# Decoder layer on eight cores: how the first projection's inputs are loaded, in what pieces they are used, and what TensorE does before them

## The edit

The first `win` tile comes in two loads of one chunk each, and the layout of all `win` tiles changes so that a chunk is contiguous. `xt` moves from SyncE's queue to the head of ScalarE's, and the five tables come in one load of 92 KB behind it. `wx` is issued behind the second `win` tile and no longer behind the fourth. The first pair of chunks is split into two parts, and with it go a second wait, a second PSUM bank and one more step in the order of TensorE's work. TensorE runs 16 products of a tile of ones, whose result nobody reads, before it waits for `xt`.

```diff
-CONV_PARTS = [range(0, 2), range(2, 4), range(4, 6), range(6, 7), range(7, 8)]
+CONV_PARTS = [range(0, 1), range(1, 2), range(2, 4), range(4, 6), range(6, 7), range(7, 8)]
-WARM = 4
+WARM_UP, WARM = 16, 4
...
-        cw, cb = sb("cw", [P, DC, TAPS]), sb("cb", [P, DC])
-        bdt, dsk, neg_a = sb("bdt", [P, DC]), sb("dsk", [P, DC]), sb("neg_a", [P, DC, NS])
+        per_channel = sb("per_channel", [P, DC * (TAPS + 3 + NS)])
+        (neg_a, cw, cb, bdt, dsk are slices of it)
...
-        win = sb("win", [P, 2 * PAIRS, KC, 2 * P], F32, win_mem)
+        win = sb("win", [P, 2 * PAIRS, 2, KC, P], F32, win_mem)
...
         def projected(d):
-            return (prep_ps if d == DC - 1 else bank[d // 2])[:, d % 2 * P:(d % 2 + 1) * P]
+            held = att_ps[1] if d == 0 else prep_ps if d == DC - 1 else bank[d // 2]
+            return held[:, d % 2 * P:(d % 2 + 1) * P]
...  (SyncE)
-            load("xt", xt[:, :, :], x_t)
-            for p in range(PAIRS):
-                load(f"win{p}", win[:, p, :, :], w_in[p])
-            load("wx", wx[:, :, :], w_x)
+            load("win0", win[:, 0, 0, :, :], w_in[0][:, 0])
+            load("win0b", win[:, 0, 1, :, :], w_in[0][:, 1])
+            for p in range(1, PAIRS):
+                load(f"win{p}", win[:, p, :, :, :], w_in[p])
+                if p == 1:
+                    load("wx", wx[:, :, :], w_x)
             sp.wait_ge(wdt_zero, 1)
             load("wdt", wdt[0:RK, :], w_dt)
...  (GpSimd)
+            pool.memset(ones[:, :], 1.0).then_inc(ones_set, 1)
             pool.memset(wdt[:, :], 0.0).then_inc(wdt_zero, 1)
             pool.memset(ident[:, :], 0.0)
             pool.memset(two_eyes[:, :], 0.0)
             pool.memset(sel[:, :, :, :], 0.0)
-            pool.memset(ones[:, :], 1.0)
...  (ScalarE)
-            load("cw", cw[:, :, :], conv_w)
-            load("cb", cb[:, :], conv_b)
-            load("bdt", bdt[:, :], b_dt)
-            load("a", neg_a[:, :, :], a_log)
-            load("dsk", dsk[:, :], d_skip)
+            load("xt", xt[:, :, :], x_t)
+            load("per_channel", per_channel[:, :], consts)
...  (TensorE)
-                need(pe, f"win{CONV_PARTS[e][0] // 2}")
+                need(pe, "win0b" if e == 1 else f"win{CONV_PARTS[e][0] // 2}")
...
+            pe.wait_ge(ones_set, 1)
+            for _ in range(WARM_UP):
+                pe.matmul(prep_ps[:, 0:P], ones[:, :], ones[:, :], start=True, stop=True)
             need(pe, "xt")
             project(0)
             project(1)
             project(2)
             ssm(0)
             project(3)
             ssm(1)
             project(4)
             ssm(2)
+            project(5)
+            ssm(3)
             project_gate(0)
-            ssm(3)
             ssm(4)
+            ssm(5)
             project_gate(1)
             project_gate(2)
```

More of the change, by code:

```diff
@@ L85, in out_step, with decoder @@
     return max(NH * BC * (d + 1) - 1 + LAG + OUT_LAG, OUT_FIRST + d)
-def decoder(nc, x_tok, x_t, ctx, ctx_t, w_in, conv_w, conv_b, w_x, w_dt, b_dt, a_log, d_skip, w_out,
+def decoder(nc, x_tok, x_t, ctx, ctx_t, w_in, consts, w_x, w_dt, w_out,
             wq, wk, wv, wo, bo, gain, gate_w, up_w, down_w, gate_s, up_s, down_s, out):
@@ L110, in decoder @@
         eps_ln, eps_rms, tiny = sb("eps_ln", [P, 1]), sb("eps_rms", [P, 1]), sb("tiny", [P, 1])
-        cw, cb = sb("cw", [P, DC, TAPS]), sb("cb", [P, DC])
-        bdt, dsk, neg_a = sb("bdt", [P, DC]), sb("dsk", [P, DC]), sb("neg_a", [P, DC, NS])
+        per_channel = sb("per_channel", [P, DC * (TAPS + 3 + NS)])
+        neg_a = per_channel[:, 0:DC * NS].rearrange("p (d n) -> p d n", d=DC)
+        cw = per_channel[:, DC * NS:DC * (NS + TAPS)].rearrange("p (d t) -> p d t", d=DC)
+        cb, bdt, dsk = [per_channel[:, DC * (NS + TAPS + i):DC * (NS + TAPS + i + 1)] for i in range(3)]
         bo_sb, g8, us_sb = sb("bo_sb", [P, 1]), sb("g8", [P, 1]), sb("us_sb", [P, FC])
@@ L179, in decoder @@
         x2t_ps, norm_ps = [prep_ps, att_ps[0]], [prep_ps, q_ps[2]]
-        names = (["xt", "cw", "cb", "bdt", "dsk", "a", "wx", "wdt", "wk", "wv", "wo", "wq", "bo", "gain", "us", "wout",
+        names = (["xt", "per_channel", "win0b", "wx", "wdt", "wk", "wv", "wo", "wq", "bo", "gain", "us", "wout",
                   "ds", "gs", "x_res", "gw", "uw", "dw", "c_all"] + [f"win{p}" for p in range(2 * PAIRS)]
@@ L191, in need @@
                 engine.wait_ge(landed[n], 16 * parts.get(n, 1))
-        const_step, const_done, wdt_zero = sem("const_step"), sem("const_done"), sem("wdt_zero")
+        const_step, const_done, wdt_zero, ones_set = (
+            sem("const_step"), sem("const_done"), sem("wdt_zero"), sem("ones_set"))
         neg_step, ones_r_done, wk_hi_done, wk_lo_done, g8_done = (
@@ L343, in _ @@
             pool.wait_ge(const_done, 1)
-            need(pool, "dsk")
+            need(pool, "per_channel")
             pool.tensor_tensor(diag_d[:, :, :], ident[:, :].unsqueeze(1).to_broadcast([P, DC, P]),
@@ L455, in silu @@
                 act.activation(xs[:, first:first + n, :], xs[:, first:first + n, :], ACT.Silu).then_inc(xs_done, 1)
-            need(act, "cw", "cb")
+            need(act, "per_channel")
             tap0(0)
@@ L463, in _ @@
             act.preload_act_table_set(LOG_EXP)
-            need(act, "a")
             act.activation(neg_a[:, :, :], neg_a[:, :, :], ACT.Exp).then_inc(neg_step, 1)
@@ L678, in convolve @@
                                                  in1=new, op0=ALU.mult, op1=ALU.add).then_inc(conv_step, 1)
-            need(dve, "cw")
+            need(dve, "per_channel")
             for e in range(len(CONV_PARTS)):
@@ L703, in dt_bounded @@
                 dve.wait_ge(dt_full, e + 1)
-                if e == 0:
-                    need(dve, "bdt")
                 for c, held in enumerate(dt_held(e)):
@@ L968, in project @@
             def project(e):
-                need(pe, f"win{CONV_PARTS[e][0] // 2}")
+                need(pe, "win0b" if e == 1 else f"win{CONV_PARTS[e][0] // 2}")
                 for d in CONV_PARTS[e]:
                     for k in range(KC):
-                        mm = pe.matmul(projected(d), win[:, d // 2, k, d % 2 * P:(d % 2 + 1) * P],
+                        mm = pe.matmul(projected(d), win[:, d // 2, d % 2, k, :],
                                        xt[:, k, :], start=(k == 0), stop=(k == KC - 1))
@@ L987, in project_gate @@
             def project_gate(c):
-                h, pair, col = c // 4, PAIRS + c // 2, c % 2 * P
+                h, pair = c // 4, PAIRS + c // 2
                 if c % 2 == 0:
@@ L992, in project_gate @@
                 for k in range(KC):
-                    mm = pe.matmul(att_ps[h][:, c % 4 * P:(c % 4 + 1) * P], win[:, pair, k, col:col + P], xt[:, k, :],
+                    mm = pe.matmul(att_ps[h][:, c % 4 * P:(c % 4 + 1) * P], win[:, pair, c % 2, k, :], xt[:, k, :],
                                    start=(k == 0), stop=(k == KC - 1))
@@ L1363, in lay_out @@
         "ctx_t": c(ctx.reshape(BC, L, KC, P).transpose(0, 3, 2, 1)),
-        "w_in": c(a["L0_attn_W_in"].reshape(2 * PAIRS, 256, KC, P).transpose(0, 3, 2, 1)),
-        "conv_w": by_part(a["L0_attn_conv_w"]),
-        "conv_b": col(a["L0_attn_conv_b"]),
+        "w_in": c(a["L0_attn_W_in"].reshape(2 * PAIRS, 2, P, KC, P).transpose(0, 4, 1, 3, 2)),
+        "consts": c(np.concatenate([
+            by_part(a["L0_attn_A_log"]).reshape(P, -1), by_part(a["L0_attn_conv_w"]).reshape(P, -1),
+            col(a["L0_attn_conv_b"]), col(a["L0_attn_b_dt"]), col(a["L0_attn_D"])], axis=1)),
         "w_x": by_part(a["L0_attn_W_x"].T),
         "w_dt": c(a["L0_attn_W_dt"].T),
-        "b_dt": col(a["L0_attn_b_dt"]),
-        "a_log": by_part(a["L0_attn_A_log"]),
-        "d_skip": col(a["L0_attn_D"]),
         "w_out": by_part(a["L0_attn_W_out"].T),
```

## The program it belongs to

```python
def _L0_attn_ref(hidden_states, W_in, conv_w, conv_b, W_x, W_dt, b_dt, A_log, D, W_out):
    proj = hidden_states @ W_in.T                       # (b, 64, 512) @ (512, 2048)
    x, gate = (proj[..., :D_IN], proj[..., D_IN:])      # D_IN = 1024
    xpad = jnp.pad(x, ((0, 0), (K - 1, 0), (0, 0)))     # K = 4
    xc = conv_b
    for j in range(K):
        xc = xc + conv_w[:, j] * xpad[:, j:j + L, :]
    x = jax.nn.silu(xc)
    ssm = x @ W_x.T                                     # 64 columns: ts, Bm, Cm
    ts, Bm, Cm = rms_forward of each part
    dt = jax.nn.softplus(ts @ W_dt.T + b_dt)
    A = -jnp.exp(A_log)
    # scan over the 64 steps: state = state * exp(dt A) + dt x B ; y = sum_n state C
    y = ys + x * D
    y = y * jax.nn.silu(gate)
    return y @ W_out.T
...
x = _layernorm(x + _L0_attn_ref(x, ...))
x = _layernorm(x + _L0_xattn_ref(x, ctx, ctx, ...))
x = _layernorm(x + _L0_ffn_ref(x, ...))
```

## Baseline

| quantity | value |
|---|---|
| time, median of 3 runs (lowest to highest) | 170.44 us (170.44 to 171.22) |
| the profiled execution's own time | 170.12 us |
| its span on the slowest core (core 4) | 168.6 us |
| spans of the eight cores | 166.1 to 168.6 us |
| mean granted TensorE clock | 0.969 to 0.973 on seven cores, 0.998 on core 5 |
| busy: TensorE, VectorE, ScalarE, GpSimd | 82%, 65%, 54%, 51% |
| first product of the projection starts | 7.83 us |
| the complete `ssm` is read by VectorE | 21.77 us |
| first scan starts | 30.80 us |

### Profiler output for the unedited kernel

The page is one execution under the profiler, slowest core; times in us unless marked ns, Lnnn a source line. Parts: engine busy times, 40 slices in busy tenths (PEclk is TensorE's granted clock), DMA queues, the critical chain, the costliest instruction groups (busy, mean ns, idle before and its releaser), DMA issues.

```text
span 168.6 us, 3111 instructions; the slowest of 8 cores (166.1 to 168.6 us)
## 1 busy us (share of the span) xinstructions
PE 137.5 (82%) x830; PEld 104.2 (62%) x830; DVE 109.3 (65%) x209; ACT 91.7 (54%) x251; POOL 85.7 (51%) x93
## 2 busy tenths in 40 slices
PE   0199878989783693999999999979996888999960
PEld 0199867869562592873678778514355635889860
DVE  0007836798979998979389990267998454445462
ACT  1114567999999757559655050025768744145521
POOL 7904008979999888989879780202456000000000
PEclk9999999999999789699999999999999999999997
DMA  4999930788907990000000000099999940000001
GB/s 107 208 323 328 293 41 8 257 241 285 268 14 218 269 381 11 0 0 0 4 0 0 0 4 0 7 333 305 325 242 300 354 166 2 4 0 0 0 0 62
DMA packets 7072, 22.58 MB, mean 134 GB/s; under 512 B 3296, under 2 KB 3824, under 8 KB 6032
## 3 DMA queue, kind: packets, MB, share of 16 engines
q1 hardware_dynamic: 5440, 11.28, 23.5%
q0 software_dynamic: 864, 11.01, 20.4%
q10 hardware_dynamic: 752, 0.10, 0.4%
HBM read 22.12 MB, written 0.27 MB: 133 GB/s over the span
## 4 chain that ended last, share of the span: by engine, by line
PE 48%; DVE 15%; issue 13%; ACT 12%; POOL 4%; DMA 4%; DVEq 1%; ACTq 0%; SPq 0%; POOLq 0%
PE bank L1303 7%; PE bank L1061 7%; PE bank L973 5%; PE bank L1035 5%; PE bank L1074 4%; DMA win<-in_w_in 4%; DVE state L741 4%; ACT decay L509 3%; PE bank L1118 3%; PE bank L1326 3%; POOL eq L420 2%; DVE xs L677 1%; PE bank L1109 1%; PE bank L1206 1%; PE bank L1107 1%
## 5 line engine op out<-in xcount | busy, mean ns | idle before, releaser
L509 ACT ACTIVATE decay<-dt,neg_a 128x126 f32<-128x126 f32 x128 | 39.2, 389 | 9.1 <-DVE state L741 9.1
L378 POOL TENSOR_TENSOR prod<-state,c_all 128x512 f32<-128x512 f32 x31 | 40.6, 1325 | 3.9 <-DVE state L741 2.8
L741 DVE TENSOR_TENSOR_SCAN state<-decay,bank 128x512 f32<-128x512 f32 x32 | 37.9, 1208 | 4.6 <-PE bank L1035 4.3
L1061 PE MATMUL bank<-prod,ident 128*128 128x128 f32 x160 | 22.2, 289 | 0.5 <-POOL prod L385 0.5
L1061 PEld LDWEIGHTS bank<-prod,ident 128*128 128x128 f32 x160 | 21.1, 204 | 1.8 <-issue 1.5
L1035 PE MATMUL bank<-diag_hi,du_t 128*128 128x512 f32 x32 | 17.2, 538 | 5.0 <-DVE state L741 4.6
L973 PE MATMUL bank<-xt,win 128*128 128x128 f32 x64 | 10.1, 329 | 7.8 <-DMA win<-in_w_in 7.8
L385 POOL TENSOR_TENSOR prod<-prod 128x512 f32<-128x512 f32 x12 | 15.6, 1296 | 1.7
L677 DVE SCALAR_TENSOR_TENSOR xs<-bank,cw,xs 128x126 f32<-128x126 f32 (+2 forms) x24 | 6.8, 340 | 13.9 <-ACT xs L448 13.5
L973 PEld LDWEIGHTS bank<-xt,win 128*128 128x128 f32 x64 | 9.7, 242 | 7.8 <-issue 7.8
L1035 PE MATMUL bank<-diag_lo,du_t 128*128 128x512 f32 x32 | 12.9, 402 | 0.0
(11 more groups left out here) (165 smaller groups left out, 286.9 us busy)
## 6 DMA issues: line engine op xcount, KB each, us to landing
win<-in_w_in SPq DMA_DIRECT2D x8, 512.0 KB, 12.4
gw<-in_gate_w POOLq DMA_DIRECT2D x2, 1792.0 KB, 12.0
uw<-in_up_w POOLq DMA_DIRECT2D x2, 1792.0 KB, 13.3
dw<-in_down_w POOLq DMA_DIRECT2D x2, 1792.0 KB, 20.4
wout<-in_w_out SPq DMA_DIRECT2D x1, 2048.0 KB, 14.4
c_all<-c_rows SPq DMA_DIRECT2D x1, 1024.0 KB, 6.8
gs_bc<-in_gate_s SPq DMA_DIRECT2D x1, 896.0 KB, 16.0
c<-in_ctx SPq DMA_DIRECT2D x4, 128.0 KB, 8.5
```

The lines of the kernel that those rows point to most:

```text
L378: pool.tensor_tensor(prod[:, q % PRING, :, b * L:(b + 1) * L], state[:, u % SRING, :, :], c_all[:, h * GH:(h + 1) * GH, b * L:(b + 1) * L] ...
L509: ins = act.activation(decay[:, q % DRING, :, n, 1:L], dt[:, d, :].rearrange("p (b l) -> p b l", b=BC)[:, :, 1:L], ACT.Exp, scale=neg_a[:, ...
L741: dve.tensor_tensor_scan(state[:, u % SRING, :, :].rearrange("p n l -> p (n l)"), decay[:, q % DRING, b, :, :].rearrange("p n l -> p (n l) ...
L1061: mm = pe.matmul(to, ident[:, :], prod[:, q % PRING, n, :], start=False, stop=(h == NH - 1 and n == left - 1))
```

## Timing with the edit

Run time went down by 0.7%.

| quantity | before | after |
|---|---|---|
| time, median of 20 runs each | 170.72 us | 169.78 us |
| ratio of the times, 95% interval | | 0.993 (0.9905 to 0.9954) |
| core 4 of the profiled execution: span | 168.6 us | 165.8 us |
| core 4: first product of the projection | 7.83 us | 7.34 us |
| core 4: complete `ssm` read by VectorE | 21.77 us | 20.02 us |

By the ratio the kernel after is 0.7% (1.2 us) faster, by the medians 0.94 us. The ratio leaves out executions that are more than 1.5% above the fastest of their kernel, seven of the 20 after and none before, and only one of the seven (181.25 us) had a clock held far down (0.80), so that with the other six (171.4 to 173.1 us) counted the mean is 170.31 us against 170.66, a gain of 0.35 us. An interval worked out by resampling these 19 and 20 times reaches from 0.994 to 1.002.

The account below looks back on a forecast made before the run. The lead-in was taken as a chain of first weight tile, three projection pairs and VectorE's last taps, with the rest chained on the complete `ssm`: 170.44 - 0.9 = 169.5 us, range 168.0 to 170.7 us.

Parts of the forecast that it names:

- The products of ones start near 1.4 and end near 7.6 us, about when the first weights are there.: TensorE before the projection: the products run from 1.4 to 7.6 us, so projections begin no later and at warm pace.
- TensorE alone would be done with three pairs 2.3 us sooner.: Projection on TensorE: three pairs, 7.92 us before, would finish about 2.3 us sooner at warm pace, counting TensorE alone.
- `wx` ahead costs the third tile 0.7 us, and the better stream wins about as much.: Loads: `wx` costs 0.7 us or more; `xt` beside the first half and one table load win back about as much.
- `wx` as nothing but a cost.: Loads: `wx`, 256 KB at 355 GB/s, was counted only as 0.7 us or more ahead of the third tile.
- The third pair is projected from 13.3 to 15.2 us instead of 14.0 to 15.75, and the last taps start at 16.0 us.: End of the projection: third pair from about 13.3 to 15.2 us; VectorE's last taps near 16.0 instead of 16.75 us.
- One table load for five helps the stream.: Loads: one table load for five, together with `xt` beside the first half, should win back about 0.7 us.
- The lead-in's gain shifts through to the end.: Behind the lead-in: work chained on the complete `ssm` shifts along by 0.9 us, from 170.44 to 169.5 us.
- Nothing outside the span.: Outside the cores' span: the prediction has no term and takes only the lead-in's 0.9 us off the whole time.
- The clock's dips later in the span: Later in the span: one dip more or longer would give 171.5 us; slower by over 0.5% had chance 0.14.

## Afterwards

### Why the prediction was right in its figure and wrong in its steps

The time was forecast at 169.5 us, 0.9 us less than before; measured were 169.78 us against 170.72, and a ratio of 0.993 (1.2 us). Over 19 of the 20 executions after (all but one of 181.25 us) and the 20 before, the mean fell by only 0.35 us, since six of them took 171.4 to 173.1 us; the longest before took 171.59 us.

The main cause of the gain is that two things which held back the complete `ssm` went together: the slow pace of TensorE at the head of the projection, and `wx`. Before the change TensorE's first 20 or so records ran at half pace on the core shown (5 in 0.6 us against 8), and the three pairs of chunks took 7.92 us. The complete `ssm` was read 8.0 us after the third pair started or 6.1 us after `wx` landed, whichever was later, on each of the eight cores. On six cores that was the third pair, which TensorE began 0.5 to 2.2 us after its weights were there; on two it was `wx`, and on two of the six `wx` was within 0.1 us of it. With 16 products of ones run while TensorE waited for the loads, the three pairs take 5.61 us. Put alone into the old kernel they gave 0.997 (0.9934 to 1.0005), because then all eight cores read `ssm` 6.1 us after `wx`, which landed at 14.7 us in the mean. Everything else of the change without the ones gave 1.0009 (0.9969 to 1.0049); in its one profile the slow pace accounts for 0.3 of the 0.9 us by which `ssm` is read later than in a repeat of the changed kernel and later weights for the rest, so how much of that ratio is the pace is not settled. In the changed kernel `wx` lands at 10.6 us, out of the way, and the third pair starts 0.13 us after its tile landed on seven of eight cores: the third tile is the limit now.

The intervals of the times do not separate every one of these kernels: a repeat of the changed kernel gave 0.996 (0.9919 to 1.0001). The mean spans of the cores do, with standard errors of 0.06 to 0.10 us: 167.5 us before, 166.8 with the ones alone, 167.0 with the rest of the change alone, 166.2 to 166.4 with both.

Step by step:

- **The products of ones start near 1.4 and end near 7.6 us, about when the first weights are there.** Right: 1.41 to 7.51 us on core 4, and ends between 6.8 and 8.2 us on the other cores of two profiles. They cost something on early cores (core 0 had its inputs at 5.8 us and began at 6.7; core 2 had them at 5.4 and began at 7.9, and its third pair started 0.4 us after its tile), which is less than the pace gives back.
- **TensorE alone would be done with three pairs 2.3 us sooner.** Right: 5.61 instead of 7.92 us with the ones alone.
- **`wx` ahead costs the third tile 0.7 us, and the better stream wins about as much.** Right in sign and near in size, in the means of single executions: with `wx` put back behind the fourth tile the third tile lands at 11.3 us, against 12.1 before the change and 12.3 in the repeat of the changed kernel. So `wx` ahead cost about 1.0 us and the rest won about 0.9. What won it is open.
- **`wx` as nothing but a cost.** This step missed. The prediction does not say that `wx`, landing at 15.6 us, was as good as limiting already, and that the split of the first pair puts the first share of `ssm`, and with it `wx`, ahead of the third pair in TensorE's order. With `wx` behind the fourth tile the kernel took 173.35 us, a ratio of 1.0163: on core 0 TensorE waited 2.38 us for it with the third tile there, and then ran 3.30 us for a pair at the 1.2 GHz level.
- **The third pair is projected from 13.3 to 15.2 us instead of 14.0 to 15.75, and the last taps start at 16.0 us.** The third pair had started at 13.80 us before, and it ran from 12.00 to 14.03 us after; the last taps started at 15.03 us. The prediction has the third tile near 12.8 us and gives no reason for another half microsecond before its products; measured were 0.13 us. Its steps also give only 0.75 us at the last taps (16.75 to 16.0), and nothing in them leads from there to the 0.9 us of the sum.
- **One table load for five helps the stream.** Not so in time: with five loads again the ratio was 0.9934 (0.9894 to 0.9974), the same as with one.
- **The lead-in's gain shifts through to the end.** Nearly right in the mean of the cores, but the sum left out that the time is that of the slowest of eight. In the repeat the complete `ssm` was read 1.0 us sooner in the mean of the cores, 1.9 us on the best and 0.4 us on the last (21.8 us against 22.2). Over the executions the repeat's mean core span is 1.3 us shorter and that of the slowest core 0.9 us. The change made the cores' loads uneven: in each pair of cores one got its first weights at 5.2 to 6.0 us and the other at 7.1 to 7.6 us, where before all eight lay between 6.8 and 7.7.
- **Nothing outside the span.** The prediction has no term for it, and there is one: the time exceeds the slowest core's span by 1.55 us in the mean in the kernels without the products of ones and by 1.8 us in all those with them. With it the repeat's 0.9 us become the 0.7 us of its ratio. What this quarter of a microsecond is stays open.

So that the figure came out close is in part luck. On core 4 the complete `ssm` was read 1.75 us sooner, almost twice the 0.9 us of the sum, but core 4 was not typical: in the same execution the mean of the cores was 0.5 us later than before, and in the repeat 1.0 us sooner. The gain in the cores' mean span (1.2 to 1.3 us) was put too low, and the losses from the slowest core and outside the span were not in the sum at all. With `xt` moved back ahead of the weights on one queue, the first landings lie within 1.1 us again and the ratio is 0.9903 (0.9869 to 0.9938), which fits that reading without proving it.

What stays open: what the split of the first pair is worth by itself was not tried, since the loads of the first tile go with it; nor is it known why the third tile is late on some cores. The second queue is not all of it, as one core had it late without. The clock's dips later in the span, the prediction's way to a slower time, did not show up as a loss: seven cores of the repeat read 0.969 to 0.986 in the mean and one 0.998, against 0.969 to 0.973 and one 0.998 before.

### What to carry to other kernels

Before changing a lead-in, compute for each stage the later of "inputs landed" and "engine ready": here the slow pace of TensorE's first products and the late `wx` stood one right behind the other, so the cure of the pace alone gave 0.3%, the rest alone nothing in time, and both together 0.4 to 0.7%. Work that is moved earlier in an engine's order moves the deadline of every load it names; move that load too, or it costs more than the change gives. And where the metric is the slowest core, look at the landings on all cores: a lead-in that is shorter in the mean and uneven between the cores gives only part of its gain. Look, too, at all executions and not only at the fastest, since what makes some of them slow may be the change itself.

### What the runs showed of the hardware

TensorE's first products run at half pace, and the profile's column of the granted clock reads 1.00 for those rows. Without the ones, core 0 (us, busy and records, granted clock, DMA share, GB/s):

```profile
5.80:8.00 2.20, 2.18 (x10) 1.00 0.96 268
8.00:10.00 2.00, 2.00 (x11) 1.00 1.09 360
...
12.30:14.00 1.70, 1.70 (x18) 1.00 0.91 292
```

The column is no measurement there: the kept trace has no entry of the clock before 11.5 us on this core, and full clock is printed where there is none. The first entry, at the full level of 2.4 GHz, comes just where the spacing of the records falls from 0.21 to 0.11 us, on this core and on all the others. It stands at 10.7 to 13.8 us in the kernel before and at 4.4 to 7.6 us in the kernels with the products of ones, ahead of their first projection. So at the start of a kernel the pace has to be read from the count of records and not from that column. On core 3 of the first profile of after, where TensorE paused 3.2 us for the third tile, there are entries, and the fall is in both:

```profile
12.80:15.90 3.10, 0.00 (x0) 1.00 0.84 289
15.90:17.50 1.60, 1.57 (x10) 0.70 1.02 320
17.50:19.10 1.60, 1.60 (x10) 0.50 0.98 366
19.10:21.00 1.90, 1.90 (x16) 0.77 1.06 302
```

A late tile can thus be paid twice: once as the wait, and once as a pair of 3.2 us instead of 2.0 behind it. It is not so each time: on core 6 of the same profile TensorE began the third pair 2.3 us after the second ended, and it took 2.0 us. The Trainium skill describes this in "TensorE: Matmul & The Clock Gate", section "HAM oscillation — how this bites in real kernels": a wait for DMA lets the clock fall, and the next group of products starts cold. The trace agrees, with a granted clock of 0.50 after the pause, though on this core the fall comes only within the next pair (0.70 over its first 1.6 us).

The early and the late core of a pair is the other surprise: 4.1 against 6.6 us from issue to landing for the same 256 KB on cores 2 and 3. The Trainium skill's "HBM Reference", section "Specifications (TRN2)", says that the two cores of a pair share the bandwidth of one memory domain. The landings by pairs agree with that; but that page's equal share when both stream is not what these first loads got, and the runs do not show by what the one core is preferred.
